# A shared expert in 11 instead of 12 gate-up tiles and 17 instead of 18 down products, and a transpose moved behind a group's gate-up

## The chip, the cores and the metric

The kernel runs on one core of a Trainium2 chip. The core has five engines that run their own instruction lists and meet only at semaphores: PE (matrix products), DVE (vector work), ACT (activations, copies), POOL (here: indirect DMAs) and SP (here: plain DMAs). The metric is the device time of one execution in microseconds (us); of several executions the median counts.

## The reference, cut to what matters

Two layers work on 2048 tokens of 512 numbers each. The first is a small mixture of experts with a normalisation ahead of it. The second is the one that matters here:

```python
# h: normalised tokens [2048, 512]; 64 experts, 6 per token, 192 slots per expert
slot = flat * C + jnp.minimum(pos, C - 1)             # place of each (token, choice) in its expert's list
buf = zeros(E * C, H).at[slot].set(x[tok])            # expert e's 192 rows
out = einsum(silu(buf @ Wg[e].T) * (buf @ Wu[e].T), Wd[e])
y = sum(out[slot] * topk_w)
shared = silu(x @ Sg.T) * (x @ Su.T) @ Sd.T           # inner width 704, every token
return x + tanh(g) * (y + shared)
```

The change concerns the line `shared`, whose inner width of 704 is five times 128 and a rest of 64, and the moment at which the list of slots is turned for the experts.

## The kernel before, in words

The program has three long phases on PE. Phase A is the first layer, in 19 token tiles. Phase B is the shared expert together with the routing, in eight groups of 256 tokens (`GROUP` = 2 tiles of 128; g = 0 to 7). Phase C is the 64 experts, one after the other.

Every product of two float32 matrices is made of three products of parts: each operand is split into a high part (rounded, type fp32r) and a low part (the remainder), and high x high, high x low and low x high are added in PSUM (`split_product`, lines 1284 to 1286; line 1431 for the down products). ACT makes the high part by a copy, DVE the low part by a subtraction.

A group of phase B runs on PE as `stepB`: six calls of `gate_up` (m = 0 to 5), the turn of the next group's tokens (`turn_group`, line 1410, eight transposes), then `down`. The inner width of 704 is cut into tiles of 128, 128, 128, 128, 96 and 96 (`MST`). A `gate_up` makes two products of a tile, gate and up, each of 4 pieces of the inner sum by 3 parts: 24 matmuls over 256 columns. `down` makes, for each of the two token tiles q, 6 x 3 matmuls over 512 columns; all tiles but the last stand first, behind the wait `pe.wait_ge(s_blo, 6 * g + 5)` (the low part of tile 4).

Behind each gate-up tile comes a chain: ACT `Silu` of the gate part (line 650), DVE product with the up part (line 1164), ACT high part (line 654), DVE low part (line 1166). In groups 0 to 2 DVE does the routing in the gaps of this chain, one step behind each tile in the order of a list (`gaps`). Its result is the slot number of every token's choices (`slot_of`, line 1111, behind tile 4 of group 2). POOL then writes token numbers into a list in DRAM with 96 indirect scatters (line 532), SP loads that list (`slot_list`, semaphore `s_lc`), PE turns it with one transpose (line 1485), DVE copies it out and makes row indices (`slot_lists`, lines 1130 and 1137), and POOL gathers the rows of experts 0 and 1 (line 544). PE turns expert 0's rows (`turn_x`, line 1477), ACT and DVE split them (lines 691 and 1195), and `stepC(0)` can begin (lines 1535 and 1537). Each engine runs its list in order.

Three more places matter. `count` and `ranks` (lines 1447, 1454, 1455) are PE's part of the routing in group 1; `ranks` waits for DVE's line 1078. Behind group 2, `turn_over` (line 1464) turns the weights of overflowing choices. `residB` (line 1155, DVE) adds a group's result to its rows, and SP stores them.

Of the kernel before, what the change touches and what calls it, by code (L numbers as in the profile page):

```python
# [51 lines left out]
MST = [P] * 4 + [96] * 2  # L52
MSO = [P * min(i, 4) + 96 * max(i - 4, 0) for i in range(6)]
# [21 lines left out]
def build(nc, x, tid, ctxT, g_x, g_f, gateT, wgu, wdA, wdB, sgu, sdA, sdB, out):  # L75
# [6 lines left out]
    with ctx:  # L82
# [50 lines left out]
        def region(start):  # L133
            at = [start]

            def alloc(name, shape, dt):
# [154 lines left out]
        s_gu, s_suB, s_acB = sem("gateup_done"), sem("siluB_ready"), sem("actB_product")  # L291
        s_bhi, s_blo, s_dn = sem("actB_hi"), sem("actB_lo"), sem("downB_done")
# [21 lines left out]
                    [(SGU + i * H, H, MST[i]) for i in range(6)]  # L314
# [30 lines left out]
        def _(sp):  # L345
# [13 lines left out]
            for i in range(KH + 2):  # L359
                sp.wait_ge(s_x1, i + 1)  # L360
                if i < KH:
                    o = i * 2 * MS
                    sp.dma_start(raw[:, o:o + 2 * MS], sgu[:, o:o + 2 * MS]).then_inc(s_sh[0], 16)
                elif i == KH:
                    sp.dma_start(raw[:, SGU:SGU + 4 * H], sdA).then_inc(s_sh[1], 16)
                else:
                    sp.dma_start(raw[0:96, SGU + 4 * H:SGU + SD], sdB).then_inc(s_sh[1], 16)
# [215 lines left out]
        def _(act):  # L583
# [35 lines left out]
            for n_, (lo, n, r) in enumerate(SH_CHUNKS):  # L619
                if n_ == KH:  # L620
                    act.wait_ge(s_sh[1], 32)
                nc.scalar.activation(sh_part(0, lo, n, r), raw[0:r, lo:lo + n], ACT.Copy).then_inc(s_shhi, 1)
# [20 lines left out]
            def stepB(g, gp, more):  # L643
                for m in range(6):
                    n = 6 * g + m
                    r = MST[m]
# [3 lines left out]
                    nc.scalar.activation(suB[0:r, m % 2, :], PS[0:r, 2 + m % 2, 0:GN], ACT.Silu).then_inc(s_suB, 1)  # L650
# [3 lines left out]
                    nc.scalar.activation(actB[0:r, 0, m, :], acB[0:r, m % 2, :], ACT.Copy).then_inc(s_bhi, 1)  # L654
                if more:
                    hiB(g + 1, 1 - gp)
# [117 lines left out]
        def _(dve):  # L774
# [200 lines left out]
            for n_, (lo, n, r) in enumerate(SH_CHUNKS):  # L975
                dve.wait_ge(s_shhi, n_ + 1)
                v.tensor_tensor(sh_part(1, lo, n, r), raw[0:r, lo:lo + n],
                                sh_part(0, lo, n, r).bitcast(F32), ALU.subtract).then_inc(s_shlo, 1)
            def loB(g, gp):
# [178 lines left out]
            def stepB(g, gp, more, routing=()):  # L1158
                for m in range(6):
                    n, r = 6 * g + m, MST[m]  # L1160
                    dve.wait_ge(s_suB, n + 1)
                    if not isinstance(g, int) or n > 1:
                        dve.wait_ge(s_bhi, n - 1)
                    v.tensor_tensor(acB[0:r, m % 2, :], PS[0:r, 2 + m % 2, GN:2 * GN], suB[0:r, m % 2, :], ALU.mult).then_inc(s_acB, 1)  # L1164
                    dve.wait_ge(s_bhi, n + 1)
                    v.tensor_tensor(actB[0:r, 1, m, :], acB[0:r, m % 2, :], actB[0:r, 0, m, :].bitcast(F32),
# [3 lines left out]
                if more:  # L1170
# [4 lines left out]
                    for step in routing[10:]:  # L1175
                        step()
            for step in before_b2:
                step()
# [5 lines left out]
            stepB(NGRP - 1, 1, False, [slot_lists])  # L1184
# [93 lines left out]
        def _(pe):  # L1278
# [134 lines left out]
            def gate_up(g, gp, m):  # L1413
                n, r = 6 * g + m, MST[m]
                if not isinstance(g, int) or n > 1:
                    pe.wait_ge(s_acB, n - 1)
                for u in range(2):
                    terms = []
                    for k in range(KH):
                        lo = k * 2 * MS + u * MS + MSO[m]  # L1420
                        terms.append((sh_part(0, lo, r), sh_part(1, lo, r), hTg[:, gp, 0, k, :], hTg[:, gp, 1, k, :]))
                    last = split_product(PS[0:r, 2 + m % 2, u * GN:(u + 1) * GN], terms)
                last.then_inc(s_gu, 1)

            def down(g, gp):
                def part(q, ms):
                    for m in ms:
                        r = MST[m]
                        lo = SGU + m * H
                        for pa, pb in ((0, 0), (0, 1), (1, 0)):  # L1430
                            last = mm(PS[:, 4 + q, :], actB[0:r, pa, m, q * P:(q + 1) * P], sh_part(pb, lo, H, r),  # L1431
                                      start=(m == 0 and pa == pb), stop=(m == 5 and pa == 1))
                    return last
# [3 lines left out]
                for q in range(GROUP):  # L1437
                    part(q, range(5))
                pe.wait_ge(s_blo, 6 * g + 6)
                for q in range(GROUP):  # L1440
                    part(q, [5]).then_inc(s_dn, 1)
# [186 lines left out]
```

## Time and profile before

| what | value |
|---|---|
| three runs | 1199.18, 1201.58, 1201.92 us; median 1201.58 us |
| span of the profiled execution | 1199.7 us |
| the profiled execution's own time | not recorded beside its span; the median of the runs stands 1.9 us above the span |
| busy share of the span | PE 95%, DVE 72%, ACT 61%, POOL 41% |
| start of phase B's products, of expert 0 | 198.82, 424.60 us |
| mean granted clock of PE | 0.981 of 2.4 GHz |

Busy of PE is summed from matmuls whose ends are modelled, so neighbours overlap: the distance between the starts of two matmuls is what one costs, not its duration. The granted clock is 1.00 at 2.4 GHz and 0.50 at 1.2 GHz.

### The profile page before, as it was taken

To read this page: it belongs to the slowest core of one execution; us is meant where nothing else is said; L and a number is where in the kernel's file an instruction comes from. 1 tells how busy PE (TensorE), PEld (TensorE's weight loads), DVE (VectorE), ACT (ScalarE), POOL (GpSimd) and SP (SyncE) were. 2 spreads that over 40 slices of the span, in tenths; PEclk is the share of its full clock that TensorE was granted. 3 is DMA by queue.
4 is the path that set the end of the run, shared out by engine and by line. 5 is a ranking of instruction groups with operands and counts; after the bars stand their busy time and mean duration, and the time that the engine had idled before them with its cause. 6 is when DMAs were issued, how large, how long until landed. Compare 5 with 4: busy or idle time off the path is not lost.

```text
span 1199.7 us, 25556 instructions
## 1 busy us (share of the span) xinstructions
PE 1139.8 (95%) x7221; PEld 1002.3 (84%) x7222; DVE 867.0 (72%) x1935; ACT 735.6 (61%) x1499; POOL 497.6 (41%) x457
## 2 busy tenths in 40 slices
PE   4999979999999699999999999999999999999992
PEld 4788866999999688889888898888988889888881
DVE  7687754764323288888888888888888888888861
ACT  3222243222211278888888888888888888888851
POOL 4444310007777324444344443444434444344423
PEclk9999989999999899999999999999999999999997
DMA  4453250114435168888788888888888888898838
GB/s 173 149 186 121 88 208 24 54 54 133 133 125 143 50 214 273 256 259 260 242 270 261 255 261 247 271 255 257 260 248 272 257 258 263 246 272 258 258 48 140
DMA packets 70511, 240.03 MB, mean 200 GB/s; under 512 B 13391, under 2 KB 15567, under 8 KB 61582
## 3 DMA queue, kind: packets, MB, share of 16 engines
q1 hardware_dynamic: 38446, 169.60, 42.1%
q0 software_dynamic: 32032, 70.01, 23.3%
q8 instruction: 18, 0.29, 0.1%
q14 instruction: 15, 0.12, 0.0%
HBM read 193.25 MB, written 48.46 MB: 201 GB/s over the span
## 4 chain that ended last, share of the span: by engine, by line
PE 81%; POOL 8%; issue 4%; DVE 2%; DMA 2%; ACT 1%; SPq 0%; POOLq 0%; DVEq 0%; ACTq 0%
PE PS L1535 24%; PE PS L1552 22%; PE PS L1537 11%; POOL slot_token L532 7%; PE PS L1284 5%; PE PS L1286 5%; PE PS L1285 5%; PE PS L1477 4%; PE PS L1431 2%; PE PS L1390 1%; PE PS L1314 1%; PE PS L1341 1%; DMA rows<-x_rows 1%; PE PS L1382 1%; POOL out L577 1%
## 5 line engine op out<-in xcount | busy, mean ns | idle before, releaser
L1535 PE MATMUL PS<-xT,parts 128*128 128x384 f32 (+1 forms) x1536 | 433.4, 353 | 0.0
L1537 PE MATMUL PS<-xT,parts 128*128 128x192 f32 (+1 forms) x1536 | 386.8, 252 | 0.0
L559 POOL DMA_INDIRECT out<-ot,tokc x128 | 186.1, 1454 | 382.7 <-ACT ot L741 349.0
L1190 DVE TENSOR_TENSOR parts<-raw,parts 128x704 fp32r<-128x704 f32 (+2 forms) x448 | 336.8, 797 | 2.1 <-ACT parts L680 0.3
L680 ACT ACTIVATE parts<-raw 128x704 fp32r<-128x704 f32 (+2 forms) x448 | 299.9, 711 | 4.2 <-PE PS L1431 4.2
L1535 PEld LDWEIGHTS PS<-xT,parts 128*128 128x128 f32 (+1 forms) x1536 | 275.1, 179 | 11.3
L1552 PE MATMUL PS<-parts,actC 128*96 128x512 f32 (+1 forms) x1152 | 280.9, 397 | 0.0
L1537 PEld LDWEIGHTS PS<-xT,parts 128*128 128x128 f32 (+1 forms) x1536 | 278.5, 181 | 2.8
L1552 PEld LDWEIGHTS PS<-parts,actC 128*96 128x96 f32 (+1 forms) x1152 | 181.2, 162 | 71.9 <-DVE actC L1232 0.5
L544 POOL DMA_INDIRECT xg<-token_rows,gtok x128 | 134.5, 1051 | 66.7 <-issue 38.4
L532 POOL DMA_INDIRECT slot_token<-tok_id,slot_of x96 | 96.7, 1007 | 138.8 <-DVE slot_of L1111 109.9
L1221 DVE TENSOR_TENSOR guC<-PS,xlC 128x384 f32<-128x384 f32 (+1 forms) x192 | 106.3, 554 | 55.8 <-ACT xlC L702 55.7
L702 ACT ACTIVATE xlC<-PS 128x384 f32<-128x384 f32 (+1 forms) x192 | 93.5, 487 | 67.8 <-PE PS L1537 67.8
L1228 DVE TENSOR_TENSOR acC<-guC,suC 128x192 f32<-128x192 f32 (+1 forms) x192 | 70.5, 367 | 55.3 <-ACT suC L708 55.3
L1284 PE MATMUL PS<-hTg,parts 128*128 128x256 f32 (+1 forms) x384 | 109.7, 286 | 0.4 <-DVE acB L1164 0.4
L1285 PE MATMUL PS<-hTg,parts 128*128 128x256 f32 (+1 forms) x384 | 109.1, 284 | 0.0
L1286 PE MATMUL PS<-hTg,parts 128*128 128x256 f32 (+1 forms) x384 | 109.1, 284 | 0.0
L714 ACT ACTIVATE actC<-acC 128x192 fp32r<-128x192 f32 (+1 forms) x192 | 69.3, 361 | 46.5 <-DVE acC L1228 46.4
L650 ACT ACTIVATE suB<-PS 128x256 f32<-128x256 f32 (+1 forms) x48 | 18.3, 381 | 126.5 <-PE PS L1286 126.5
L741 ACT ACTIVATE ot<-PS,wcol 96x512 f32<-96x512 f32 x128 | 79.5, 671 | 1.6 <-PE PS L1552 1.6
L708 ACT ACTIVATE suC<-guC 128x192 f32<-128x192 f32 (+1 forms) x192 | 69.9, 364 | 7.4 <-DVE guC L1221 2.3
L1284 PEld LDWEIGHTS PS<-hTg,parts 128*128 128x128 f32 (+1 forms) x384 | 70.9, 185 | 1.0 <-DVE acB L1164 0.6
(206 smaller groups left out, 1482.1 us busy)
## 6 DMA issues: line engine op xcount, KB each, us to landing
raw<-wgu SPq DMA_DIRECT2D x64, 1408.0 KB, 6.1
raw<-wdA SPq DMA_DIRECT2D x64, 512.0 KB, 6.6
raw<-wdB SPq DMA_DIRECT2D x64, 192.0 KB, 8.0
xrow<-x_rows SPq DMA_DIRECT2D x8, 1024.0 KB, 6.2
token_rows<-rows SPq DMA_DIRECT2D x4, 1152.0 KB, 12.0
raw<-ctxT SPq DMA_DIRECT2D x4, 1024.0 KB, 10.1
out<-xrow SPq DMA_DIRECT2D x8, 512.0 KB, 2.8
out<-fb POOLq DMA_DIRECT2D x8, 512.0 KB, 12.0
```

The costliest lines, as they stand in the source:

```text
L532: pool.indirect_dma_start(slot_token, bass.IndirectOffsetOnAxis(ap=slot_of[:, i, k:k + 1], axis=0), tok_id[:, i:i + 1], None, bounds_check ...
L544: pool.indirect_dma_start(xg[:, par, c, :], None, token_rows, bass.IndirectOffsetOnAxis(ap=gtok[:, par, c:c + 1], axis=0), bounds_check=T ...
L559: pool.indirect_dma_start(out, bass.IndirectOffsetOnAxis(ap=tokc[:, par, c:c + 1], axis=0), ot[:, par, c, :], None, bounds_check=T - 1, oo ...
L680: nc.scalar.activation(w_part(par, 0, lo, n, r), raw[0:r, par * WE + lo:par * WE + lo + n], ACT.Copy).then_inc(s_whi, 1)
L1190: v.tensor_tensor(w_part(par, 1, lo, n, r), raw[0:r, par * WE + lo:par * WE + lo + n], w_part(par, 0, lo, n, r).bitcast(F32), ALU.subtract ...
L1221: v.tensor_tensor(guC[0:MT[m], m, :, :], PS[0:MT[m], cbank(par, m), 0:CAP], xlC[0:MT[m], m, :, :], ALU.add).then_inc(s_cg, 1)
L1284: mm(dst, ah, bh, start=(n == 0), stop=False)
L1285: mm(dst, ah, bl, start=False, stop=False)
L1286: last = mm(dst, al, bh, start=False, stop=(n == len(terms) - 1))
L1535: mm(PS[0:r, b0 + u, 0:2 * CAP], w_part(par, 0, lo, r), xT[:, par, k, :, :].rearrange("p t n -> p (t n)"), start=(k == 0), stop=False)
L1537: last = mm(PS[0:r, b0 + u, 0:CAP], w_part(par, 1, lo, r), xT[:, par, k, 0, :], start=False, stop=(k == KH - 1))
L1552: last = mm(PS[0:HC, 4 + c, :], actC[0:r, par, pa, m, c * HC:(c + 1) * HC], w_part(par, pb, WGU + m * H, H, r), start=(m == 0 and pa == pb ...
```

## The change

The inner width is cut into five tiles of 128 and one rest of 64. Tiles 0 to 4 have gate and up products as before. For the rest, the 64 gate columns and the 64 up columns lie side by side in the weights, and one product of 12 matmuls makes both: gate in partitions 0 to 63 of PSUM, up in 64 to 127. So a group has 5 x 24 + 12 = 132 gate-up matmuls instead of 144.

The rest's activation is made twice, in partitions 0 to 63 and 64 to 127: ACT does two `Silu` of 64 partitions and DVE two products of 64 partitions, where there was one each. The rest of the down weights is loaded twice, too, and its upper copy is replaced by its low part. One matmul then adds high x high and high x low at once, a second one low x high and low x low: two instead of three, so `down` has 2 x 17 = 34 matmuls instead of 36.

In group 7, PE's transpose of the slot list stood behind gate-up tile 0; it now stands behind the whole gate-up. The turn of expert 0's rows stood ahead of `down(7)`; it now stands behind it. On DVE the copy of the list stood behind tile 0's low part; it now stands behind the last tile's.

The core of the diff:

```diff
-MST = [P] * 4 + [96] * 2
-MSO = [P * min(i, 4) + 96 * max(i - 4, 0) for i in range(6)]
+MSW = MS // P
+MSR = MS - MSW * P
...
-                    sp.dma_start(raw[0:96, SGU + 4 * H:SGU + SD], sdB).then_inc(s_sh[1], 16)
+                    for half_ in range(2):
+                        sp.dma_start(raw[half_ * MSR:(half_ + 1) * MSR, SGU + MSW * H:SGU + SD], sdB).then_inc(s_sh[1], 16)
...
+                        nc.scalar.activation(suB[MSR:P, m % 2, :], PS[0:MSR, 2 + m % 2, 0:GN], ACT.Silu).then_inc(s_suR, 1)
+                        nc.scalar.activation(suB[0:MSR, m % 2, :], PS[0:MSR, 2 + m % 2, 0:GN], ACT.Silu).then_inc(s_suB, 1)
...
+                        dve.wait_ge(s_suR, g + 1)
                         dve.wait_ge(s_bhi, n - 1)
+                        v.tensor_tensor(acB[MSR:P, m % 2, :], PS[MSR:P, 2 + m % 2, 0:GN], suB[MSR:P, m % 2, :], ALU.mult)
+                        dve.wait_ge(s_suB, n + 1)
+                        v.tensor_tensor(acB[0:MSR, m % 2, :], PS[MSR:P, 2 + m % 2, 0:GN], suB[0:MSR, m % 2, :], ALU.mult).then_inc(s_acB, 1)
...
-            stepB(NGRP - 1, 1, False, [slot_lists])
+            stepB(NGRP - 1, 1, False)
...
+                cols = [(m * P, 0), (MSW * P + m * P, GN)] if m < MSW else [(2 * MSW * P, 0)]
+                for w0, o in cols:
                     terms = []
                     for k in range(KH):
...
+                def rest(q):
+
+                    for pa in range(2):
+                        last = mm(PS[:, 4 + q, :], actB[:, pa, MSW, q * P:(q + 1) * P], sh_part(0, SGU + MSW * H, H),
+                                  start=False, stop=(pa == 1))
                     return last
...
-                    if not more and m == 1:
-
-                        pe.wait_ge(s_lc, 16)
-                        nc.tensor.transpose(PS[0:HC, 0, 0:2 * E], slot_list[:, :], ident[:, :]).then_inc(s_lct, 1)
                     gate_up(g, gp, m)
...
                 if more:
                     turn_group(g + 1, 1 - gp)
+                    down(g, gp)
                 else:
+                    pe.wait_ge(s_lc, 16)
+                    nc.tensor.transpose(PS[0:HC, 0, 0:2 * E], slot_list[:, :], ident[:, :]).then_inc(s_lct, 1)
+                    down(g, gp)
                     turn_x(0, 0)
-                down(g, gp)
```

PE, group 7, before, in two pieces (lines 1284 to 1286 are gate-up matmuls, 1485 the list's transpose, 1477 the turn of expert 0's rows, 1431 down, 1535 expert 0):

```order
L1286 MATMUL PS<-hTg,parts 128x256
L1485 MATMUL PS<-ident,slot_list 96x128 [waits slot_list_loaded]
L1284 MATMUL PS<-hTg,parts 128x256 [waits actB_product]
...
L1286 MATMUL PS<-hTg,parts 96x256
L1477 MATMUL PS<-ident,xg 128x96 [waits slot_list_ready,hTg_lo,expert_rows_loaded0]
L1477 MATMUL PS<-ident,xg 128x96 x7
L1431 MATMUL PS<-parts,actB 128x512 [waits shared_added,actB_lo]
L1431 MATMUL PS<-parts,actB 128x512 x29
L1431 MATMUL PS<-parts,actB 128x512 [waits actB_lo]
L1431 MATMUL PS<-parts,actB 128x512 x5
L1535 MATMUL PS<-xT,parts 128x384 [waits xT_lo,w_lo,over_wT_ready,actB_product]
```

The same place of the changed kernel (line 1306 ends the gate-up, 1520 is the list's transpose, 1452 and 1458 down, 1505 the turn of the rows, 1562 expert 0):

```order
L1306 MATMUL PS<-hTg,parts 128x256
L1520 MATMUL PS<-ident,slot_list 96x128 [waits slot_list_loaded]
L1452 MATMUL PS<-parts,actB 128x512 [waits shared_added,actB_lo]
L1452 MATMUL PS<-parts,actB 128x512 x29
L1458 MATMUL PS<-parts,actB 128x512 [waits actB_lo]
L1458 MATMUL PS<-parts,actB 128x512 x3
L1505 MATMUL PS<-ident,xg 128x96 [waits slot_list_ready,hTg_lo,expert_rows_loaded0]
L1505 MATMUL PS<-ident,xg 128x96 x7
L1562 MATMUL PS<-xT,parts 128x384 [waits xT_lo,w_lo,over_wT_ready,actB_product]
```

Five gate-up tiles that stood behind the list's transpose now stand ahead of it, and the turn of the rows changed places with the down products.

DVE of the changed kernel at the end of group 7 (lines 1180 and 1182 are the rest's two products, 1184 its low part, 1141 the copy of the list, 1148 the row indices, 1210 low parts of expert 0's weights, 1215 of its rows, 1166 `residB`):

```order
L1180 TENSOR_TENSOR acB<-PS,suB 64x256 [waits actB_hi,siluB_rest_ready]
L1182 TENSOR_TENSOR acB<-PS,suB 64x256 [waits siluB_ready]
L1184 TENSOR_TENSOR actB<-acB,actB 128x256 [waits actB_hi]
L1141 COPY list_T<-PS 96x128 [waits slot_list_turned]
L1148 TENSOR_SCALAR gtok<-list_T 96x2 [waits slot_list_ready]
L1148 TENSOR_SCALAR gtok<-list_T 96x2
L1210 TENSOR_TENSOR parts<-raw,parts 128x704 [waits w_hi] x4
L1215 TENSOR_TENSOR xT<-PS,xT 128x2x192 [waits xT_hi] x2
L1166 SCALAR_TENSOR_TENSOR xrow<-PS,tg,xrow 128x512 [waits downB_done] x2
```

Before, the copy and the indices stood behind tile 0's low part, ten instructions earlier; now only the weights' low parts, the rows' and `residB` stand behind them in DVE's list.

## Rows read from the trace of the kernel before

**Rows 1.** The page: chain that ended last, share of the span by line.

```profile
PE PS L1535 24%; PE PS L1552 22%; PE PS L1537 11%; POOL slot_token L532 7%; PE PS L1284 5%; PE PS L1286 5%; PE PS L1285 5%; PE PS L1477 4%; PE PS L1431 2%; PE PS L1390 1%; PE PS L1314 1%; PE PS L1341 1%; DMA rows<-x_rows 1%; PE PS L1382 1%; POOL out L577 1%
```

**Rows 2.** Timeline of PE around the slot list: start, us, engine, line, operation, idle before.

```profile
399.49 0.45 PE L1485 MATMUL PS<-ident,slot_list 128*96 128x128 f32 x1 [9.33 <-DMA slot_list<-slot_token]
...
415.68 0.82 PE L1477 MATMUL PS<-ident,xg 96*128 96x96 f32 x8
416.29 8.48 PE L1431 MATMUL PS<-parts,actB 128*128 128x512 f32 x36
424.60 0.34 PE L1535 MATMUL PS<-xT,parts 128*128 128x384 f32 x1
```

**Rows 3.** Timeline of POOL: scatters of the slot list (96 in all), gathers of rows.

```profile
271.03 0.98 POOL L532 DMA_INDIRECT slot_token<-tok_id,slot_of  x1 [109.89 <-DVE slot_of L1111]
272.32 2.28 POOL L532 DMA_INDIRECT slot_token<-tok_id,slot_of  x1 [0.30 <-issue]
...
295.09 1.23 POOL L532 DMA_INDIRECT slot_token<-tok_id,slot_of  x1 [0.30 <-issue]
...
395.64 0.97 POOL L532 DMA_INDIRECT slot_token<-tok_id,slot_of  x1 [0.30 <-issue]
402.67 0.97 POOL L544 DMA_INDIRECT xg<-token_rows,gtok  x1 [0.30 <-issue]
```

**Rows 4.** The page: the scatters as a group, busy, mean ns of one, idle before.

```profile
L532 POOL DMA_INDIRECT slot_token<-tok_id,slot_of x96 | 96.7, 1007 | 138.8 <-DVE slot_of L1111 109.9
```

**Rows 5.** Timeline of PE at the end of groups 0 and 1.

```profile
217.86 8.50 PE L1431 MATMUL PS<-parts,actB 128*128 128x512 f32 x36
226.20 0.28 PE L1284 MATMUL PS<-hTg,parts 128*128 128x256 f32 x1
226.32 0.28 PE L1285 MATMUL PS<-hTg,parts 128*128 128x256 f32 x1
...
243.49 0.39 PE L1454 MATMUL PS<-mask,before 128*128 128x512 bf16 x1
245.16 8.50 PE L1431 MATMUL PS<-parts,actB 128*128 128x512 f32 x36
```

**Rows 6.** Timeline of DVE in groups 0 to 2.

```profile
217.39 0.42 DVE L1166 TENSOR_TENSOR actB<-acB,actB 96x256 fp32r<-96x256 f32 x1 [0.48 <-ACT actB L654]
...
232.63 0.42 DVE L1164 TENSOR_TENSOR acB<-PS,suB 128x256 f32<-128x256 f32 x1 [0.76 <-ACT suB L650]
...
242.53 0.21 DVE L1078 TENSOR_SCALAR cm<-PS 128x64 f32<-128x64 f32 x1
...
269.95 0.29 DVE L1111 SCALAR_TENSOR_TENSOR slot_of<-key,none 128x128 uint32<-128x128 f32 x1
...
272.53 1.22 DVE L1116 TENSOR_TENSOR z<-z,z 128x1024 f32<-128x1024 f32 x1
```

**Rows 7.** Windows: four stretches: length, PE busy (instructions), granted clock, DMA share, GB/s.

```profile
151.00:152.00 1.00, 0.03 (x1) 1.00 0.00 0
...
393.00:393.50 0.50, 0.00 (x0) 0.76 0.04 1
...
403.00:403.50 0.50, 0.50 (x4) 0.50 0.93 175
403.50:404.00 0.50, 0.50 (x6) 1.00 0.65 258
```

**Rows 8.** Timeline of PE just behind the slot list's transpose.

```profile
400.17 0.41 PE L1286 MATMUL PS<-hTg,parts 128*128 128x256 f32 x1
400.38 0.41 PE L1284 MATMUL PS<-hTg,parts 128*128 128x256 f32 x1
```

**Rows 9.** Timeline of PE and of DVE: token rows turned for expert 1, low part.

```profile
431.30 0.82 PE L1477 MATMUL PS<-ident,xg 96*128 96x96 f32 x8
...
433.57 0.55 DVE L1195 TENSOR_TENSOR xT<-PS,xT 128x384 fp32r<-128x384 f32 x1
```

**Rows 10.** View of tile xg: from issue to landing of the gathers.

```profile
DMA to landing us min/median/max: 3.2/5.2/6.3
```

More of the change, by code:

```diff
@@ L313, in build @@
         SH_CHUNKS = [(k * 2 * MS, 2 * MS, P) for k in range(KH)] + \
-                    [(SGU + i * H, H, MST[i]) for i in range(6)]
+                    [(SGU + i * H, H, P) for i in range(6)]
         W_CHUNKS = [(k * 2 * M, 2 * M, P) for k in range(KH)] + \
@@ L653, in stepB @@
                         act.wait_ge(s_dn, GROUP * g)
-                    nc.scalar.activation(actB[0:r, 0, m, :], acB[0:r, m % 2, :], ACT.Copy).then_inc(s_bhi, 1)
+                    nc.scalar.activation(actB[:, 0, m, :], acB[:, m % 2, :], ACT.Copy).then_inc(s_bhi, 1)
                 if more:
@@ L972, in _ @@
             norm2(NT - 1, 0)
-            for n_, (lo, n, r) in enumerate(SH_CHUNKS):
+            for n_, (lo, n, r) in enumerate(SH_CHUNKS[:-1]):
                 dve.wait_ge(s_shhi, n_ + 1)
@@ L978, in _ @@
                                 sh_part(0, lo, n, r).bitcast(F32), ALU.subtract).then_inc(s_shlo, 1)
+            dve.wait_ge(s_shhi, len(SH_CHUNKS))
+            rest = slice(SGU + MSW * H, SGU + SD)
+            v.tensor_tensor(parts[MSR:P, rest], raw[MSR:P, rest], parts[MSR:P, rest].bitcast(F32),
+                            ALU.subtract).then_inc(s_shlo, 1)
             def loB(g, gp):
@@ L1413, in gate_up, with whole @@
             def gate_up(g, gp, m):
-                n, r = 6 * g + m, MST[m]
+                n = 6 * g + m
                 if not isinstance(g, int) or n > 1:
                     pe.wait_ge(s_acB, n - 1)
-                for u in range(2):
+                cols = [(m * P, 0), (MSW * P + m * P, GN)] if m < MSW else [(2 * MSW * P, 0)]
+                for w0, o in cols:
                     terms = []
                     for k in range(KH):
-                        lo = k * 2 * MS + u * MS + MSO[m]
-                        terms.append((sh_part(0, lo, r), sh_part(1, lo, r), hTg[:, gp, 0, k, :], hTg[:, gp, 1, k, :]))
-                    last = split_product(PS[0:r, 2 + m % 2, u * GN:(u + 1) * GN], terms)
+                        lo = k * 2 * MS + w0
+                        terms.append((sh_part(0, lo, P), sh_part(1, lo, P), hTg[:, gp, 0, k, :], hTg[:, gp, 1, k, :]))
+                    last = split_product(PS[:, 2 + m % 2, o:o + GN], terms)
                 last.then_inc(s_gu, 1)
             def down(g, gp):
[L1426 to L1432, printed above, removed]
+                def whole(q, m):
+                    lo = SGU + m * H
+                    for pa, pb in ((0, 0), (0, 1), (1, 0)):
+                        mm(PS[:, 4 + q, :], actB[:, pa, m, q * P:(q + 1) * P], sh_part(pb, lo, H),
+                           start=(m == 0 and pa == pb), stop=False)
+                def rest(q):
+                    for pa in range(2):
+                        last = mm(PS[:, 4 + q, :], actB[:, pa, MSW, q * P:(q + 1) * P], sh_part(0, SGU + MSW * H, H),
+                                  start=False, stop=(pa == 1))
                     return last
@@ L1437, in down @@
                 for q in range(GROUP):
-                    part(q, range(5))
+                    for m in range(MSW):
+                        whole(q, m)
                 pe.wait_ge(s_blo, 6 * g + 6)
                 for q in range(GROUP):
-                    part(q, [5]).then_inc(s_dn, 1)
+                    rest(q).then_inc(s_dn, 1)
             def count():
```

32 lines of the change are left out of this document (20 added, 12 removed).

## The prediction

> **What bounds the kernel now.** I read the page's chain first [rows 1]. Nearly all of it is PE, but 7% are POOL's scatters of the slot list: a stretch in which PE is not the limit. So the second view is PE's timeline around that list [rows 2]. The list's transpose starts at 399.49 us after 9.33 us without work, so PE had been idle since 390.16. Behind it come five gate-up tiles, the turn of expert 0's rows (415.68), 36 down products (416.29) and expert 0 (424.60). From the transpose to expert 0 are 25.11 us, and none of it overlaps POOL's work.
>
> The third view says when the list can be there [rows 3]. POOL's first scatter starts at 271.03, released by DVE's slot numbers; the last of 96 starts at 395.64, after 124.6 us in strict sequence, each about 0.97 of work and 0.30 of issue. Landing, loading and PE's start take 3.85 us more. What PE does between 271 and 399 cannot bring the list forward; only what lies ahead of the slot numbers can. Behind expert 0, PE goes on through the experts, which the change leaves alone, so I take a shift of expert 0's start as a shift of the end.
>
> **What the removed products are worth.** Gate-up matmuls start 0.12 us apart; 36 down products fill 217.86 to 226.20, so 0.232 us each [rows 5]. A group loses 12 x 0.12 = 1.44 and 2 x 0.232 = 0.46 us of PE, 1.90 together; eight groups lose 15.2 us. That is not the gain, since most of it lies beside POOL's scatters. Group by group up to the slot numbers:
>
> Group 0: down waits for the low part of tile 4, which DVE ends at 217.39 + 0.42 = 217.81, and down starts at 217.86 [rows 5, 6]. The shorter gate-up only brings PE to that wait earlier: nothing. Down is 0.46 shorter. DVE gets one more product (0.42) in a stretch without idle time, but by tile 1 of group 1 it waits 0.76 us for ACT, that is for PE [rows 6], so from there the extra 0.42 is hidden and everything is 0.46 earlier.
>
> Group 1: the gate-up would end 0.46 + 1.44 earlier, but `ranks` (243.49) waits for DVE's line 1078, which ends at 242.53 + 0.21 = 242.74 and moves with the tiles, to 242.28. So `ranks` starts near 242.3, 1.2 earlier. Down's 0.46 makes 1.66.
>
> Group 2: the slot numbers (269.95) stand behind tile 4, whose place is set by gate-ups of unchanged length. They come 1.66 earlier, and so does the whole row of scatters: first one at 269.4, PE's transpose near 397.8. **First term: -1.7 us.** The bounds: 0.46, where group 1 gives nothing, and 2 x 1.90 = 3.8, where no wait takes anything.
>
> The rest of the PE gain (group 2's own 1.90 and 1.90 in each of groups 3 to 6) is paid into the wait for the list. PE comes to group 7 about 11 us earlier, makes its whole gate-up (132 x 0.12 = 15.8 us) by 392, and waits some 6 us.
>
> **What moves behind the list.** Now only the transpose, 34 down products, the turn and the split of the rows stand between the list and expert 0.
>
> Clock: PE stopped at 390.16, and the granted clock fell to 0.50 within 393.0 to 393.5, some 3.2 us later; it was back at 1.00 from 403.5, 4.0 us after work resumed [rows 7]. A wait of 6 us will do the same, so I count the restart at 1.2 GHz. There a 256-column matmul takes 0.21 us [rows 8]; no row shows a down product at that level, and twice 0.21, 0.43 us, is an estimate from it. Of the 34, nine run in the first 3.9 us, 25 at 0.232 need 5.8. With 0.1 for the transpose that is 9.8 us (8.0 at full clock).
>
> Turn and split: the turn was hidden behind down's 36 products, and so was its split by ACT and DVE; now nothing covers them. For expert 1 the turn starts at 431.30 and DVE's second low part ends at 433.57 + 0.55 = 434.12 [rows 9]: 2.82 us, 2.9 with PE's release.
>
> Sum: 9.8 + 2.9 = 12.7 instead of 25.11. **Second term: -12.4 us**, bounds -14.2 (clock not fallen) and -10.6 (fallen again, below).
>
> Are the rows there in time? The second gather of expert 0 starts at 402.67, 3.18 behind the transpose, and landings take 3.2 to 6.3 us [rows 3, 10], so rows are in at most 9.5 us behind it; PE needs them after 9.8. Nothing is added, with a small margin. DVE's low parts of expert 0's first weights now queue behind the copy of the list, but take about 3 us of those ten. The second copy of the rest's weights is loaded in phase A, far ahead of its use; I cost it at nothing. `residB(7)` now follows the rows' split instead of preceding expert 0, with three weight parts behind it; expert 0's first sums come some 0.4 us later against its matmuls, and its third tile can absorb nearly that. Zero to 0.3.
>
> **DVE against POOL.** One scatter, at 272.32, took 2.28 us instead of 0.97, while DVE's line 1116 ran from 272.53; another, at 295.09, took 1.23 beside one of DVE's low parts [rows 3, 6]. The mean of all 96 is 1.007 [rows 4], so 96 x 0.037 = 3.5 us went this way. In the timelines two of the four wide routing steps behind the slot numbers met a scatter, and about five of 25 low parts did. The shifted program meets other scatters: from none of the wide ones (2.4 us less, at 1.31 for one and about that for the other) to all four (2.6 more). I take the same count, 0.
>
> The Trainium skill ("SBUF — State Buffer", section "Who interferes with whom") says that a VectorE instruction with two SBUF inputs contends with a GpSimd instruction that reads SBUF. By that rule, every such DVE step within the scatters may delay one, and the sum would end 9.5 us later; the trace agrees that it happens, and shows it for about a quarter of them.
>
> **The sum.** -1.7 - 12.4 + 0.1 = -14.0 us. Span 1199.7 - 14.0 = 1185.7; the runs' median stands 1.9 above the span, which gives 1187.6 us.
>
> **The rivals.**
> - *The clock falls again before expert 0.* Between down and expert 0 stand only eight short transposes and a wait of 2.2 us. In its favour: the level had been up for less than 6 us. Against it: from 151.0 PE did 0.03 us of work in one microsecond and the clock stayed at 1.00 [rows 7]. In 4 us at 1.2 GHz, at 0.21 for 0.12, some 1.8 us are lost: 1189.4.
> - *The clock does not fall in the shorter wait.* The drop came 3.2 us after the stop, and the wait is about 6 us, so it would have to be shorter than half of that. 1.8 us less: 1185.8.
> - *Every two-input DVE step meets a scatter.* Four wide ones at 1.31 and 30 narrow ones at 0.26 are 13.0 us, against 3.5 now: the list comes 9.5 later, 1197.1. Against it: most low parts within the scatters left no mark on one. Half of it gives 1192.4.
> - *The products are worth their full 15.2 us and the list is no limit.* Then PE would not have stopped for 9.33 us. If the slot numbers came the full 3.8 earlier, the sum is 2.1 lower: 1185.5.
> - *The move does not do what it says*: the rows land late, and PE stands behind down as it stood ahead of it. To take back 10.4 us, the gathers would have to land 10.7 us behind their usual 6.3. Nothing in the rows points there; this is the case without change, 1198 to 1205.
> - *Slower than before.* The clock falls in the wait, the stop behind down keeps it at 0.50, and the experts begin at 1.2 GHz. An expert takes 11.4 us (its four lines' 24 + 22 + 11 + 4% of the span, over 64 [rows 1]); at 0.21 for 0.12 it would take 8.6 us longer. To end over 0.3% later than before takes 14.0 + 3.6 = 17.6 us, a little more than two experts at that level: 1205.2 and more. For it: the restart comes in two pieces. Against it: behind 399.49 the clock came back under work of the same kind.
>
> **How the numbers follow.** Chances: the forecast 0.60, with 1186 to 1189.5 as its own range; the clock falling again 0.10; not falling, or slot numbers earlier than counted, 0.12; more contention 0.12, most of it below 1192.5; no change 0.03; slower 0.03. The runs themselves spread over 2.7 us, so 0.3%, 3.6 us, is about what tells a change from none. To leave out no more than two in ten, the range runs from 1184, a little below the cases of more gain, to 1191.8, near half of the contention. Faster 0.95, same 0.02, slower 0.03.
>
> **What would show it.** In the changed profile: down(0) still starts at 217.9 and is 0.46 shorter; the first scatter near 269.4; groups 3 to 6 some 24.4 us apart instead of 26.3; PE idle for about 6 us ahead of the transpose near 397.8, with the clock at 0.50 at its end; expert 0 at 410.5 instead of 424.6; from there on everything by the same 14 us earlier. A first scatter at or after 271, an expert 0 after 414, or an expert period other than before would prove steps of it wrong.

## The result, and the profile after

| | median (range, runs) | profiled span |
|---|---|---|
| before, beside it | 1201.01 us (1199.18 to 1201.92, 4) | 1199.7 us |
| after | 1184.38 us (1183.35 to 1187.07, 4) | 1183.6 us |

The ratio is 0.987, 95% interval 0.9855 to 0.9886: faster by 1.3%, 16.6 us in the medians and 16.1 in the spans, where 14.0 was forecast. The profiled execution of after took 1185.32 us, 1.7 more than its span and 0.94 more than the median.

PE around the slot list (after; columns as in [rows 2]). The first row is the last gate-up product of group 7; line 1520 is the list's transpose, 1452 and 1458 are down, 1505 is the turn of expert 0's rows (the last row is expert 1's), 1562 expert 0.

```profile
391.57 0.28 PE L1306 MATMUL PS<-hTg,parts 128*128 128x256 f32 x1
396.63 0.45 PE L1520 MATMUL PS<-ident,slot_list 128*96 128x128 f32 x1 [4.78 <-DMA slot_list<-slot_token]
396.73 8.43 PE L1452 MATMUL PS<-parts,actB 128*128 128x512 f32 x30
405.00 1.08 PE L1458 MATMUL PS<-parts,actB 128*128 128x512 f32 x4
405.92 0.82 PE L1505 MATMUL PS<-ident,xg 96*128 96x96 f32 x8
408.58 0.41 PE L1562 MATMUL PS<-xT,parts 128*128 128x384 f32 x1 [1.84 <-DVE xT L1215]
...
416.88 0.83 PE L1505 MATMUL PS<-ident,xg 96*128 96x96 f32 x8
```

The wait for the list is 4.78 us instead of 9.33, and from the transpose to expert 0 are 408.58 - 396.63 = 11.95 us instead of 25.11.

POOL's timeline of after, answering to [rows 3], and the page's group of scatters, answering to [rows 4]:

```profile
268.76 0.99 POOL L534 DMA_INDIRECT slot_token<-tok_id,slot_of  x1 [107.72 <-DVE slot_of L1122]
270.05 1.73 POOL L534 DMA_INDIRECT slot_token<-tok_id,slot_of  x1 [0.30 <-issue]
...
273.36 2.00 POOL L534 DMA_INDIRECT slot_token<-tok_id,slot_of  x1 [0.30 <-issue]
...
392.71 0.97 POOL L534 DMA_INDIRECT slot_token<-tok_id,slot_of  x1 [0.30 <-issue]
398.51 3.25 POOL L546 DMA_INDIRECT xg<-token_rows,gtok  x1 [4.83 <-DVE gtok L1148]
402.06 0.97 POOL L546 DMA_INDIRECT xg<-token_rows,gtok  x1 [0.30 <-issue]
```

```profile
L534 POOL DMA_INDIRECT slot_token<-tok_id,slot_of x96 | 95.9, 999 | 136.7 <-DVE slot_of L1122 107.7
```

The scatters start 2.3 us earlier and go on nearly as before: 0.67 us less in all, most of it in one scatter (1.73 instead of 2.28). New is the first gather of expert 0's rows (398.51): 3.25 us. In before the first gather took 1.00:

```profile
401.37 1.00 POOL L544 DMA_INDIRECT xg<-token_rows,gtok  x1 [4.75 <-DVE gtok L1137]
```

PE at the end of groups 0 and 1 of after, answering to [rows 5] (1482 is `ranks`):

```profile
217.11 2.11 PE L1452 MATMUL PS<-parts,actB 128*128 128x512 f32 x8 [1.37 <-DVE actB L1184]
...
241.65 0.39 PE L1482 MATMUL PS<-mask,before 128*128 128x512 bf16 x1 [0.60 <-DVE cm L1089]
```

Windows of after: the restart at the list, and expert 0's first gate-up. Behind the length stand the busy times (instructions) of PE, of PE's weight loads, DVE, ACT and POOL, then granted clock, DMA share and GB/s; all windows below have these columns.

```profile
396.00:396.50 0.50, 0.00 (x0) 0.00 (x0) 0.00 (x0) 0.33 (x1) 0.00 (x0) 0.68 0.88 306
396.50:399.50 3.00, 2.87 (x8) 2.29 (x9) 2.35 (x6) 0.00 (x0) 0.99 (x1) 0.50 0.36 135
...
400.00:405.90 5.90, 5.90 (x27) 4.81 (x26) 0.87 (x2) 0.00 (x0) 4.64 (x4) 1.00 0.40 110
...
408.60:409.80 1.20, 1.20 (x9) 1.20 (x9) 1.20 (x3) 1.20 (x3) 0.00 (x0) 1.00 0.00 0
409.80:413.20 3.40, 3.40 (x15) 3.40 (x14) 3.27 (x8) 1.20 (x4) 0.00 (x0) 0.51 0.81 260
```

Two stretches show a clock of 0.50: 3.0 us behind the list's transpose, and 3.4 us inside expert 0, although PE was busy in every microsecond from 408.6.

**Where the 16.1 us of the spans come from.** The start of phase B's products differs between executions, though the change touches phase A only in how the shared weights are loaded and split (195.0 to 198.8 us over all profiles here; 198.82 before, 198.06 after). So I count from there, stage by stage. Two starts of after that the table uses, phase B's first product and the slot numbers:

```profile
198.06 0.39 PE L1304 MATMUL PS<-hTg,parts 128*128 128x256 f32 x1
...
267.69 0.29 DVE L1122 SCALAR_TENSOR_TENSOR slot_of<-key,none 128x128 uint32<-128x128 f32 x1
```

| stage | before | after | difference |
|---|---|---|---|
| up to phase B's first product | 198.82 | 198.06 | -0.76 |
| from there to the slot numbers | 71.13 | 69.63 | -1.50 |
| slot numbers to last scatter | 125.69 | 125.02 | -0.67 |
| last scatter to the list's transpose | 3.85 | 3.92 | +0.07 |
| transpose to expert 0 | 25.11 | 11.95 | -13.16 |
| expert 0's gate-up, to the turn for expert 1 | 6.70 | 8.30 | +1.60 |
| that turn to the end | 768.40 | 766.72 | -1.68 |

### The profile page after: what moved, and what is told of

The parts are those of the page before. It is cut to its first block, busy times and chain, and to the rows that moved or that the text cites. A ratio compares the mean times of both kernels' runs of the same rounds, so it can differ in the third digit from the quotient of the medians.

```text
span 1183.6 us, 25353 instructions
## 1 busy us (share of the span) xinstructions
PE 1125.7 (95%) x7109; PEld 988.3 (84%) x7110; DVE 870.8 (74%) x1943; ACT 739.1 (62%) x1507; POOL 499.6 (42%) x457
## 4 chain that ended last, share of the span: by engine, by line
PE 80%; POOL 9%; issue 4%; DVE 3%; DMA 2%; ACT 1%; POOLq 0%; SPq 0%; DVEq 0%; ACTq 0%
PE PS L1562 25%; PE PS L1579 23%; PE PS L1564 12%; POOL slot_token L534 7%; PE PS L1304 4%; PE PS L1306 4%; PE PS L1305 4%; PE PS L1505 4%; PE PS L1452 2%; PE PS L1410 1%; PE PS L1334 1%; PE PS L1361 1%; DMA rows<-x_rows 1%; PE PS L1402 1%; POOL out L579 1%
## 5 line engine op out<-in xcount | busy, mean ns | idle before, releaser
L546 POOL DMA_INDIRECT xg<-token_rows,gtok x128 | 136.9, 1070 | 51.6 <-issue 38.4
L1304 PE MATMUL PS<-hTg,parts 128*128 128x256 f32 x352 | 100.0, 284 | 0.4 <-DVE acB L1176 0.4
L1305 PE MATMUL PS<-hTg,parts 128*128 128x256 f32 x352 | 99.6, 283 | 0.0
L1306 PE MATMUL PS<-hTg,parts 128*128 128x256 f32 x352 | 99.6, 283 | 0.0
L652 ACT ACTIVATE suB<-PS 128x256 f32<-128x256 f32 x40 | 15.3, 383 | 98.3 <-PE PS L1306 98.3
L1215 DVE TENSOR_TENSOR xT<-PS,xT 128x384 fp32r<-128x384 f32 x128 | 70.1, 548 | 6.4 <-ACT xT L696 6.4
```

Source lines behind the costliest of these rows:

```text
L546: pool.indirect_dma_start(xg[:, par, c, :], None, token_rows, bass.IndirectOffsetOnAxis(ap=gtok[:, par, c:c + 1], axis=0), bounds_check=T ...
L1304: mm(dst, ah, bh, start=(n == 0), stop=False)
L1305: mm(dst, ah, bl, start=False, stop=False)
L1306: last = mm(dst, al, bh, start=False, stop=(n == len(terms) - 1))
```

## The experiments

"Before" was measured beside each kernel. The theory: the gain is the stretch behind the list, made shorter by the move, and the tiles' own saving counts only as far as it brings the slot numbers forward or makes room for the move. The rivals are those of the prediction. In the fillings and delays below the added matmuls' results are unused.

| kernel | median us (range, runs) | before | ratio (95%) | span |
|---|---|---|---|---|
| move_only | 1194.67 (1192.53 to 1195.27, 5) | 1199.8 | 0.9956 (0.9942 to 0.9969) | 1190.8 |
| tiles_only | 1195.01 (1194.02 to 1195.33, 5) | 1199.8 | 0.9958 (0.9944 to 0.9971) | 1192.3 |
| warm | 1186.43 (1185.46 to 1188.53, 4) | 1199.8 | 0.9892 (0.9875 to 0.9909) | 1183.7 |
| pe_more | 1190.47 (1189.6 to 1193.19, 5) | 1199.8 | 0.9927 (0.9912 to 0.9941) | 1187.9 |
| pe_more2 | 1185.23 (1183.96 to 1186.2, 4) | 1201.17 | 0.9872 (0.9857 to 0.9887) | 1183.4 |
| warm2 | 1183.02 (1181.18 to 1183.89, 4) | 1201.17 | 0.9856 (0.9841 to 0.9871) | 1179.5 |
| lo_first | 1185.63 (1183.19 to 1186.03, 4) | 1201.17 | 0.9869 (0.9854 to 0.9884) | 1184.3 |
| before_split | 1200.18 (1198.67 to 1202.35, 11) | 1201.17 | 0.9999 (0.999 to 1.0008) | 1196.9 |
| warm_one | 1183.63 (1182.14 to 1184.2, 4) | 1200.57 | 0.9861 (0.9846 to 0.9877) | 1180.4 |
| best | 1181.79 (1180.74 to 1183.35, 5) | 1200.57 | 0.9848 (0.9835 to 0.9862) | 1179.5 |
| pad_end | 1234.68 (1230.79 to 1238.76, 4) | 1200.57 | 1.0296 (1.0277 to 1.0316) | 1229.1 |

**The two halves alone: move_only and tiles_only.** The first has the old tiles and the new places of the transpose, the turn and the list's copy; the second has the new tiles and the old places.

```diff
 move_only, against before (DVE's slot_lists goes behind the last tile, too)
-                    if not more and m == 1:
-                        pe.wait_ge(s_lc, 16)
-                        nc.tensor.transpose(PS[0:HC, 0, 0:2 * E], slot_list[:, :], ident[:, :]).then_inc(s_lct, 1)
...
+                    pe.wait_ge(s_lc, 16)
+                    nc.tensor.transpose(PS[0:HC, 0, 0:2 * E], slot_list[:, :], ident[:, :]).then_inc(s_lct, 1)
+                    down(g, gp)
                     turn_x(0, 0)
-                down(g, gp)
 tiles_only: after, with these lines and slot_lists back where before has them
```

> Tiles and products of before; only the list's transpose behind group 7's gate-up, and the turn of expert 0's rows behind down(7). Theory (the slot list sets the time; the removed products count only as far as they shorten what stands around it): group 7's gate-up now ends at 387.2 + 17.2 = 404.4 us, 5 us behind the list's landing, so PE does not stop there and its clock stays at 1.00; then 36 down products, 8.3, and turn and split, 2.9: expert 0 at 415.7 instead of 424.6, that is 8.9 us less than before, about 1192 us; 1.6 more if the clock falls in the stop behind down. Rival A (the move alone is the gain): 12 to 13 us less, about 1188.5. Rival B (the removed products are the gain): no change, 1201.

> 11 tiles and 17 products as in the changed kernel, but the list's transpose behind tile 0 of group 7 and the turn of the rows ahead of down(7), as before. Theory: the list comes 1.5 us earlier, PE waits some 18 us for it with the clock at 0.50 at the end, then 108 gate-up matmuls instead of 120 (1.4 less) and 34 down products (0.5 less): 3.4 us less than before, about 1197.6 us. Rival B (the removed products count in full): 15.2 us less, about 1186. Rival A (the move alone): no change, 1201.

PE at the list in move_only, then in tiles_only:

```profile
401.81 0.27 PE L1494 MATMUL PS<-ident,slot_list 128*96 128x128 f32 x1
401.83 8.49 PE L1433 MATMUL PS<-parts,actB 128*128 128x512 f32 x36
411.89 0.88 PE L1479 MATMUL PS<-ident,xg 96*128 96x96 f32 x8 [1.56 <-DMA xg<-token_rows,gtok]
```

```profile
395.87 0.45 PE L1510 MATMUL PS<-ident,slot_list 128*96 128x128 f32 x1 [17.60 <-DMA slot_list<-slot_token]
410.41 0.82 PE L1503 MATMUL PS<-ident,xg 96*128 96x96 f32 x8
```

Alone, each half gives about a third of the gain (0.44 and 0.42 of 1.3%, 5.1 and 4.8 of 16.6 us). With the move alone, PE comes to the list without any wait, 8.65 us behind the last scatter instead of 3.9: the old gate-ups are not done when the list is there. With the tiles alone PE waits 17.60 us for the list and then has the five gate-ups still to do, 22.95 us to expert 0. Only together do the gate-ups fit into the time of the scatters.

Neither number was as expected. move_only should have come out 8.9 us below before. Its expert 0 came 1.4 us late, as PE waited 1.56 us for the rows, and the clock fell inside expert 0 (its gate-up took 8.25 us instead of 6.70); from phase B's first product to the end 6.4 us were won. tiles_only, expected at 3.4 us less, gave 4.8: its scatters took 0.9 us less and its end came 1.7 us closer, neither of which had been counted.

**How much PE time the wait can take: pe_more and pe_more2.** In each of groups 3 to 6, ten or four identity matmuls are put ahead of the turn of the next tokens.

```diff
+                if not isinstance(g, int):
+                    pe.wait_ge(s_ovTc, 4)
+                    keep_warm(6, 10)      # pe_more2: keep_warm(6, 4)
                 if more:
                     turn_group(g + 1, 1 - gp)
```

> The changed kernel with ten small matmuls of the identity (about 0.114 us each, 1.14 together) more in each of groups 3 to 6, 4.6 us in all; their result is used by nothing. Theory (PE's savings behind the slot numbers are paid into the wait for the list): PE's idle time ahead of the list's transpose shrinks from 4.8 us to about 0.3, the transpose stays where it is, and the time is the same, or up to 1.3 us less since the clock does not fall there: 1183 to 1184.5 us. Rival B (PE's work counts in full): 4.6 us more, 1189.

> The run with ten more matmuls per group put in too much: one of them costs 0.23 us and not 0.114, so 2.3 us a group, 9.1 in all, more than the 4.8 us of PE's wait. Here four per group in groups 3 to 6, 0.92 a group, 3.7 in all. Theory (PE's savings behind the slot numbers are paid into the wait): PE's idle time ahead of the list's transpose falls from 4.8 us to about 1.1, the transpose stays 3.9 us behind the last scatter's start, and the time is that of the changed kernel or up to 0.8 less, as the clock does not fall in so short a wait. Rival (PE's work counts in full): 3.7 us more.

One identity matmul costs 0.22 to 0.23 us, twice what I had taken (the trace shows two records for each), so pe_more put back 4 x 10 x 0.22 = 8.8 us, 4.0 more than the wait of 4.78 holds. Its list's transpose stands 8.10 us behind the last scatter instead of 3.92, and from phase B's first product its end is 5.9 us further than that of after: 4.2 more here, 1.5 up to expert 0, where PE waits 2.09 us for the rows, 0.7 in expert 0, and 0.5 less elsewhere. pe_more2 put back 3.5. Its PE at the list, and DVE's copy of the list:

```profile
395.89 0.31 PE L1523 MATMUL PS<-ident,slot_list 128*96 128x128 f32 x1 [0.86 <-DMA slot_list<-slot_token]
395.99 7.07 PE L1452 MATMUL PS<-parts,actB 128*128 128x512 f32 x30
...
405.50 0.88 PE L1505 MATMUL PS<-ident,xg 96*128 96x96 f32 x8 [1.53 <-DMA xg<-token_rows,gtok]
```

```profile
397.28 0.29 DVE L1141 COPY list_T<-PS 96x128 f32<-96x128 f32 x1
```

The wait shrinks by 3.92 us, the time stays (0.9872, after 0.987): products saved in groups 3 to 6 are paid into the wait. A second thing shows: with the clock up, the 34 down products take 8.0 us instead of 9.35, and then PE waits 1.53 us for the rows. The rows are late because DVE is: it copies the list 1.39 us behind the transpose (0.49 in after), since the last tile's steps still stand ahead. So the wait also gives DVE time to finish group 7.

**What the clock costs: warm, warm2 and warm_one.** Identity matmuls fill the wait for the list, and in the first two also the one behind the turn of the rows.

```diff
                 else:
+                    pe.wait_ge(s_acB, 6 * NGRP)
+                    keep_warm(2, 24)      # warm2 and warm_one: 12
                     pe.wait_ge(s_lc, 16)
...
                     turn_x(0, 0)
+                    keep_warm(2, 16)      # warm2: 7; warm_one: without this line
```

> The changed kernel with 24 small matmuls of the identity in PE's wait for the list and 16 between the turn of the rows and expert 0; their result is used by nothing. Theory (the clock costs what the trace shows): granted clock 1.00 from group 7 to the experts, down(7) 1.3 us shorter and expert 0 1.6 us shorter, expert 0's turn of expert 1 at 414 instead of 416.9: 1.3 to 2.9 us less than the changed kernel, about 1182 us. Rival (the clock's level is no cost, since PE waits for the gathered rows behind down anyway): no change or up to 0.5 us more, 1184.4 to 1185.

> The run with 24 and 16 identity matmuls overshot both waits. Here 12 (2.8 us) in the wait for the list and 7 (1.6 us) between the turn of the rows and expert 0. Theory: the transpose again 3.9 us behind the last scatter's start; the granted clock stays at 1.00; down(7) ends 8.0 us behind the transpose, but the gathered rows land only some 8.5 us behind it, so the turn starts there instead of at 9.3; expert 0's gate-up takes 6.7 us instead of 8.3. Together 2.4 us less than the changed kernel. Rival (the clock level costs nothing there): no change.

> The changed kernel with 12 identity matmuls in the wait for the list alone; the stop behind down stays. Theory A (the clock falls in expert 0's first products only because it had risen a few us before, in one history of two stops): with the first stop filled, expert 0's gate-up takes 6.75 us at clock 1.00. Theory B (the stop of 2 us behind down and the short transposes bring the level down by themselves): it takes 8.3 us as in the changed kernel. Time by A: 1183, by B: 1184.5.

In warm both fillings ran over for the reason above: the list's transpose stood 5.98 us behind the last scatter instead of 3.92, expert 0 another 4.23 behind the turn (2.66 in after). It gained nothing: the ratio is 0.9892, that of after 0.987, and from phase B's first product the end is 986.6 us away, 985.5 in after. The fillings of warm2 fit. Its PE up to the turn of expert 1's rows, and then the windows of warm_one behind the turn of expert 0's rows:

```profile
391.58 2.94 PE L1313 MATMUL PS<-ident 128*128 128x128 f32 x24 [1.37 <-DVE acB L1182]
394.90 0.32 PE L1522 MATMUL PS<-ident,slot_list 128*96 128x128 f32 x1 [0.37 <-DMA slot_list<-slot_token]
395.00 7.08 PE L1452 MATMUL PS<-parts,actB 128*128 128x512 f32 x30
401.92 1.07 PE L1458 MATMUL PS<-parts,actB 128*128 128x512 f32 x4
403.50 0.88 PE L1505 MATMUL PS<-ident,xg 96*128 96x96 f32 x8 [0.52 <-DMA xg<-token_rows,gtok]
...
406.22 0.42 PE L1565 MATMUL PS<-xT,parts 128*128 128x384 f32 x1 [0.25 <-DVE xT L1215]
...
412.97 0.83 PE L1505 MATMUL PS<-ident,xg 96*128 96x96 f32 x8
```

```profile
402.70:405.40 2.70, 0.88 (x8) 0.70 (x9) 1.26 (x3) 1.78 (x4) 0.21 (x1) 1.00 0.43 135
405.40:407.40 2.00, 1.98 (x11) 2.00 (x12) 2.00 (x4) 1.32 (x3) 0.00 (x0) 0.80 0.00 0
407.40:410.90 3.50, 3.50 (x17) 3.50 (x17) 2.89 (x9) 1.48 (x3) 0.16 (x1) 0.63 1.14 343
```

From the transpose to expert 0 warm2 takes 11.32 us and warm_one 11.30, against 11.95: the first stop costs 0.65 us of the 1.36 that down loses in it (9.35 instead of 7.99), since at the full clock the rows are the limit (0.52 us of waiting). Expert 0's gate-up takes 6.75 us in warm2, 8.33 in warm_one, 8.30 in after. So the fall inside expert 0 needs no earlier fall: in warm_one it comes behind the stop behind down alone (theory B), and it costs 1.6 us.

Such a stop does not bring the fall each time. pad_end, described further down, has the same 1.84 us without work ahead of expert 0, and its clock stays at 1.00:

```profile
455.69 0.42 PE L1574 MATMUL PS<-xT,parts 128*128 128x384 f32 x1 [1.84 <-DVE xT L1215]
```

```profile
455.70:464.00 8.30, 8.30 (x60) 7.95 (x61) 7.42 (x17) 5.75 (x14) 1.91 (x2) 1.00 0.70 242
```

Of the seven kernels that have this stop, six (after, move_only, pe_more, pe_more2, lo_first, warm_one) show the fall; what spares pad_end is not shown.

The gains of the fillings are read from the stages of single profiles. The runs alone do not separate warm2 and warm_one from after: their intervals overlap its interval.

**The gather: lo_first.** The four wide low parts of expert 0's weights go ahead of the list's copy in DVE's list.

```diff
-                else:
-                    slot_lists()
...
             for k in range(KH):
                 lo_w(0, 0, k)
+            slot_lists()
             lo_x(0, 0, 0)
```

> The changed kernel with DVE's four low parts of expert 0's gate-up weights ahead of its copy of the list instead of behind it. Theory (these four wide steps, two SBUF inputs each, stall the first gather): the first gather takes 1.0 us instead of 3.25, the second starts about 2 us earlier against the list, the rows land some 7 us behind the transpose; the time itself stays within 0.5 us of the changed kernel, since down(7) with its slow restart ends later than the rows land. Rival (the first gather is long by itself, since the list has just been written): 3.25 us stays.

First DVE of after behind the list, then the first gather of lo_first:

```profile
397.12 0.29 DVE L1141 COPY list_T<-PS 96x128 f32<-96x128 f32 x1 [3.05 <-PE PS L1520]
397.44 0.23 DVE L1148 TENSOR_SCALAR gtok<-list_T 96x2 uint32<-96x2 f32 x2
397.58 3.29 DVE L1210 TENSOR_TENSOR parts<-raw,parts 128x704 fp32r<-128x704 f32 x4
```

```profile
399.48 1.01 POOL L546 DMA_INDIRECT xg<-token_rows,gtok  x1 [5.37 <-DVE gtok L1148]
```

In after, DVE's four low parts run from 397.58 to 400.87, and the gather that began at 398.51 ends at 401.76, 0.9 us behind them. With the low parts ahead of it the gather takes 1.01 us; 3.24 or 3.25 stands in each kernel that has the new order on DVE without this edit (move_only, warm, warm2, warm_one, pe_more, pe_more2, pad_end), and 1.00 in those with the old order (before, tiles_only, before_split). By the Trainium skill ("SBUF — State Buffer", section "Who interferes with whom") a VectorE instruction with two SBUF inputs contends with a GpSimd instruction that reads SBUF; the trace agrees, with 2.25 us. The time does not change (0.9869): in after, down with its slow restart ends later than the rows come.

**The fillings and the order together: best.** It is warm2 with the edit of lo_first.

> The changed kernel with both fillings of the earlier run (12 identity matmuls in the wait for the list, 7 behind the turn of the rows) and with the four low parts of expert 0's weights ahead of the list's copy. Theory (the weights' low parts hold up the first gather by 2.2 us, and the rows are the limit as soon as PE's clock is up): the first gather takes 1.0 instead of 3.25 us, PE no longer waits for the rows, the turn of the rows stands 8.1 us behind the list's transpose (8.60 with the fillings alone), expert 0 10.8 behind it, span 0.5 us below that run, about 1179 to 1180, median about 1182.5. Rival (moving the low parts ahead delays the list's copy): transpose to expert 0 stays at 11.3 or more.

Its PE, columns as before:

```profile
395.15 0.32 PE L1521 MATMUL PS<-ident,slot_list 128*96 128x128 f32 x1 [0.46 <-DMA slot_list<-slot_token]
...
403.09 0.82 PE L1504 MATMUL PS<-ident,xg 96*128 96x96 f32 x8
403.75 1.75 PE L1312 MATMUL PS<-ident 128*128 128x128 f32 x14
405.75 0.41 PE L1564 MATMUL PS<-xT,parts 128*128 128x384 f32 x1 [0.25 <-DVE xT L1213]
```

The wait for the rows is gone, the turn stands 7.94 us behind the transpose and expert 0 10.60, as the first theory said. Against warm2 that is 0.72 us; the span shows none of it, since phase A was 0.14 longer, the list came 0.07 later behind its scatters and the stretch behind expert 1's turn was 0.44 longer. Counted from phase B's first product, the end is 982.9 us away, 983.0 in warm2 and 985.5 in after. best has the lowest median of the study, though its interval overlaps those of warm2 and, narrowly, of after.

**The end: before_split and pad_end.** In after the stretch behind expert 1's turn is 1.68 us shorter; PE's work there is the same. Some 0.4 of that lies in the periods of the experts, whose sum takes one of two values in the profiles with the old tiles and with the new ones alike; the rest is at the very end, where ACT waits for a landing: 2.46 us in every profile with the new tiles, 4.0 to 4.3 in those with the old ones. Two guesses: the number of SP's transfers (before_split loads the rest of the shared down weights in two pieces, as after does), and the length of PE's list (pad_end gives after 84 more matmuls of 4 columns, 30 of them in each of two groups of a loop that runs twice).

```diff
 before_split, against before
-                    sp.dma_start(raw[0:96, SGU + 4 * H:SGU + SD], sdB).then_inc(s_sh[1], 16)
+                    for r0, r1 in ((0, 64), (64, 96)):
+                        sp.dma_start(raw[r0:r1, SGU + 4 * H:SGU + SD], sdB[r0:r1, :]).then_inc(s_sh[1], 16)
...
 pad_end, against after
+                    mm(PS[:, bank, 0:4], ident[:, :], ident[:, 0:4], start=True, stop=True)
...
+                    pad(6, 30)            # in each group of the loop, behind its gate-up
+                    pad(2, 24)            # ahead of the wait for the list
```

> The kernel before with one edit: the last two tiles of the shared down weights are loaded in two transfers (64 and 32 partitions) instead of one, so SP issues one transfer more in phase A, as the changed kernel does. Question: between the turn of the last expert's rows and the end the kernels with the old tiles take 53.3 us and those with the new ones 52.0, and ACT's wait for the last expert's last row is 4.3 against 2.5 us. Theory (the place of the later transfers depends on how many SP issued before): ACT's wait 2.5 us, 1.3 to 1.8 us less than before, about 1198.5. Rival (it comes from the tiles or from the shift in time): 4.3 us, 1200.

> The changed kernel with 84 more small matmuls in PE's list, as many as its six written-out groups have fewer than before: 30 in each of the two groups of the loop, 24 in the wait for the list (24 and 2 us, all inside waits). Their results are unused. Theory (the end is 1.8 us shorter in every kernel with the new tiles because PE's list is shorter): the last landing ACT waits for takes 3.6 us again, the end stands 768 us or more behind expert 1's turn, span 1185. Rival (something else that the new tiles bring): 1.8 us, 766.7 behind expert 1's turn, span 1183.6 or, with the clock held up in the wait, 1181 to 1182.

ACT at the end, in before_split and in pad_end:

```profile
1163.19 0.63 ACT L768 ACTIVATE last_p<-lastS 128x512 fp32r<-128x512 f32 x1 [4.02 <-DMA lastS<-ot]
```

```profile
1196.41 0.63 ACT L772 ACTIVATE last_p<-lastS 128x512 fp32r<-128x512 f32 x1 [2.46 <-DMA lastS<-ot]
```

Both guesses fall: each kernel keeps the wait of its own tiles. The cause of these 1.3 us stays open. pad_end missed in its other part: the matmuls were to hide in the waits, but 30 of 4 columns take 8.0 to 9.5 us in each of four groups, and the last 24 took 7.6 us where 2 were expected. So PE became the bound, and the list's transpose came at 442.41.

## Why the prediction was right, and where it was not

The direction, the size (1187.6 forecast, 1184.38 measured) and the mechanism hold. That the number lies inside 1184 to 1191.8 is in part luck. It is only 0.4 us from the lower bound and below the 1186 to 1189.5 that had the chance of 0.60; the bound was set there for a clock that does not fall and for slot numbers that come still earlier, and neither happened. A fall of the clock that was given 0.10 cost 1.6 us, and an end that was not foreseen gave 1.7 back.

- *The slot numbers* came 1.50 us earlier by phase B's clock, forecast 1.66. Each step of it is in the rows: down(0) starts 19.05 us behind phase B's first product, before 19.04, with 1.37 us of waiting for DVE, so group 0's shorter gate-up gives nothing; `ranks` starts 1.08 earlier (1.2 forecast), still released by DVE. All profiles with the new tiles show 69.6 to 69.7 us from phase B's first product to the slot numbers, those with the old ones 71.1 to 71.2.
- *The list as the limit.* Groups 3 to 6 are 24.4 us apart (last down product of two of them: 301.65 and, three groups on, 374.95). The rest of PE's 15.2 us went into the wait, as forecast; tiles_only and pe_more2 show it. The rival in which the products count in full is out.
- *The move* was worth 13.16, forecast 12.4. The terms: transpose and down 9.29 instead of 9.8, as the clock came back 3.0 us after work resumed and not 3.9; turn and split 2.66 instead of 2.9. That none of the 25.11 us overlaps POOL's work holds for the scatters alone: the gathers run in that stretch [rows 3].
- *The clock falls again before expert 0*: this rival, with a chance of 0.10, happened, at 1.60 us of the 1.8 that it was priced at. What I held against it, a stretch that kept 1.00 with PE nearly idle [rows 7], was one microsecond long, and the fall in after shows only 3 us behind the start of the stop. That step failed, though the fall is no rule either: in pad_end the same stop left the clock at 1.00.
- *"DVE's low parts of expert 0's first weights ... take about 3 us of those ten"*: I asked only when DVE is done, and not what POOL does meanwhile. They hold up the first gather by 2.25 us. The "small margin" of the rows was used up: in every kernel with this order on DVE whose clock stays up through down, PE waits 0.46 to 2.09 us for them.
- *DVE against POOL* I took as unchanged; the scatters took 0.67 us less (999 ns each instead of 1007). Two of the wide steps still hit (1.73 and 2.00).
- *The end* was taken as following expert 0 exactly. It came 1.68 us closer; not foreseen and not explained.

The terms add up. The sum for the span was 1185.7; 0.16 (slot numbers) - 0.67 (scatters) + 0.07 (landing of the list) - 0.76 (the move) + 1.5 (expert 0: 1.60, less the 0.1 that was added for `residB(7)`) - 1.68 (the end) - 0.76 (phase A, within its spread over the profiles) makes 1183.6. The rest of the 3.2 us between forecast and median is the distance of median and span, 0.8 us in after where 1.9 stood before: the profiled execution of after was slower than the median.

## What to carry to other kernels

Where a serial chain on another engine sets a time, the work of the busiest engine is worth something only ahead of that chain's start and behind its end: look for what can be done ahead of it, and shorten it just enough to fit; here the two edits gave a third each alone, and together more than the sum of both. When a step is moved, read what now stands around it on every engine, also which memory traffic runs beside the step that it releases. A short stop of PE can be paid twice, once in the stop and once in the slow clock some microseconds later. Useless matmuls in two such stops brought the end 2.5 us nearer to phase B's first product (983.0 instead of 985.5, one profile each), but only where their cost was measured first, so that they end before the wait does.

## What the runs showed of the hardware

- The first gather of rows by POOL takes 3.25 us instead of 1.00 beside four subtractions of 128 x 704 by DVE, and ends 0.9 us behind the last of them.
- A PE that is busy by the profile can lose its clock. Windows of pad_end, over the matmuls of 4 columns of the first group, and over 40 identity matmuls of 128 columns in phase A:

```profile
294.40:303.70 9.30, 9.30 (x62) 9.30 (x61) 1.70 (x4) 1.24 (x4) 7.17 (x8) 0.70 0.02 0
155.70:164.90 9.20, 9.17 (x82) 8.94 (x80) 8.25 (x10) 8.30 (x10) 3.22 (x3) 1.00 0.14 40
```

  PE was busy throughout in both; the first has a mean granted clock of 0.70, the second 1.00. All five stretches of 4-column matmuls in pad_end lost the clock. What decides it is not shown.
- At the full clock a float32 matmul of 4 columns, with a 128 x 128 operand of its own, costs as much as one of 128 columns. In pad_end, the 40 of 128 columns, and the first 16 of 4 columns up to the fall of the clock, with two records for each:

```profile
155.78 9.09 PE L1313 MATMUL PS<-ident 128*128 128x128 f32 x80
294.42 3.63 PE L1320 MATMUL PS<-ident 128*128 128x4 f32 x32
```

  That is 0.114 and 0.113 us for a record, 0.23 us for a matmul of either kind. The other 14 took 0.21 us for a record, most of them at 0.50.
